# Local attention, step stream of four engines: heads turned behind the query projection, output product last, lengths inverted within the step, ScalarE copies all of Y

## The chip, the cores and the metric

The kernel runs on the eight cores of one Trainium2 chip. Cores 0 to 3 (one die) work on the first element of the batch, cores 4 to 7 on the second. The time of a run is the device time of its slowest core, in microseconds (us). The profile is one execution, recorded on its slowest core, here core 6.

## The reference, cut to what matters

The network has four levels of attention, cross-attention and a feed-forward layer, each with a residual and a layer norm. The change lies in one of these twelve layers, the feed-forward layer of level 1, which is itself a stack of six local-attention transformers (512 tokens of width 128, 16 heads of 64):

```
for i in range(6):
    x = attn_layer(shift_tokens(x), Wqkv[i], q_scale[i], k_scale[i], Wo[i]) + x
    x = ffn_layer(shift_tokens(x), ln_g[i], ln_b[i], W1[i], b1[i], W2[i], b2[i]) + x

attn_layer: q, k = l2norm(q) * qs, l2norm(k) * ksc     # lengths per head
            q, k = rotated by position                 # cos, sin, xpos scale
            attn = softmax(q k^T * 8 + mask)           # own window of 32 and the one before
            out  = (attn v) @ Wo
ffn_layer:  xn = layer_norm(x);  a, gate = split(xn @ W1 + b1)
            a * gelu(gate) @ W2 + b2
```

## The kernel before, in words

`l1_ffn` (from L1756) computes the six transformers as one stream. A unit is one tile of 128 tokens of one depth: 24 units. The stage holds 27 steps, and in step s four units are at work: a = s is projected, squared and rotated; b = s − 1 has its heads turned and its scores taken; c = s − 2 has its probabilities scaled and turned, applied to the windows and projected out; e = s − 3 goes through the feed-forward layer. In steps 24 to 26 there is no a any more, then no b, then no c.

Each engine runs its own hand-written list of calls per step, strictly in that order: TensorE (L2001 to L2033), ScalarE (L2100 to L2136), DVE (L2220 to L2251), GpSimd (L2287 to L2298), and SyncE issues the loads of the next depth's weights (L1822 to L1838). Nothing plans the order; the engines meet at counting semaphores only (`wait_ge`, `then_inc`). An instruction that waits holds everything behind it on its engine.

What the calls do, by line:

- `project` (TensorE, L1851): queries (kind 0) or keys (kind 1) of a tile into banks 0 and 1; it waits until the rotation before it has read these banks (`rotated`), and for `x_shifted`, the tokens of the depth before.
- `make_square` (ScalarE, L2047), `sum_squares` (DVE, L2172), `root_lengths` (ScalarE, L2041), `invert_lengths` (DVE, L2143, L2145): the l2 norms. `take_rotations` (DVE, L2165 to L2167): cosine and sine parts from the banks. `add` (GpSimd, L2273) sums the two parts, `scale` (GpSimd, L2268) multiplies by the inverted lengths.
- `turn_heads` (TensorE, L1903) and `copy_heads` (ScalarE, L2072): four transposed pieces, two of queries and two of keys. `scores` (TensorE, L1914, L1920) into banks 2 and 3; `take_max` (DVE, L2196, L2198), `take_exp` (ScalarE, L2095).
- `sum_probs` (DVE, L2149, L2151, L2153): sum, reciprocal, multiplication of the probabilities. `turn_probs` (L1936), `copy_probs` (L2086), `turn_windows` (L1876), `copy_windows` (L2062), `apply` (L1952) in two halves r, each into banks 6 and 7; `copy_y` empties bank 6 on ScalarE (L2090) and bank 7 on DVE (L2202). `project_out` (L1962): sixteen products into one quarter of bank 5; `add_attention` (DVE, L2215 to L2218).
- Feed-forward: `centre` (L1968), `square_centre` (L2057, L2058), `variance` (L1973), `root_std` (L2066), `invert_std` (L2180), `spread_std` (L1977), `gain_norm` (L2184), `shift_norm` (L2076), `widen` (L1988, into banks 2 and 3, which `scores` uses too), `take_gelu` (L2081), `gate` (L2190), `narrow` (L1998), `add_ffn` (L2207), and on GpSimd `shift` (L2281, L2283), which writes the shifted tokens for the next depth.
- `value_products` (L1867) and `copy_products` (L2051, L2176), in the first two tiles of each depth: the value and output weights multiplied, for `project_out`.
- `bring` (L2098): a one-element activation that makes ScalarE load the table of the function that comes next.

Of the kernel before, what the change touches and what calls it, by code (L numbers as in the profile page):

```python
# [18 lines left out]
P = 128  # L19
# [25 lines left out]
WIN = 32  # L45
# [1710 lines left out]
def l1_ffn(core):  # L1756
# [7 lines left out]
    with ExitStack() as mem:  # L1764
# [10 lines left out]
        prob, turned, xwin, y = sb([P, INNER], "prob"), sb([P, WC, P], "turned"), sb([P, PER_TILE, P], "windows"), sb([P, H16, P], "y")  # L1775
# [5 lines left out]
        with core.stage("cleared", "narrowed", "shifted") as (block, cleared, narrowed, shifted):  # L1781
# [13 lines left out]
            def _(act):  # L1795
# [9 lines left out]
            max_taken, probs_ready, probs_summed, sums_inverted, probs_scaled, probs_turned, probs_copied, y_done, y_copied_a, y_copied_v, projected, \  # L1805
# [5 lines left out]
                "probs_turned", "probs_copied", "y_done", "y_copied_act", "y_copied_dve", "projected", "middle_ready", "middle_added", "centred",  # L1811
# [29 lines left out]
        def _(pe):  # L1841
# [13 lines left out]
            def value_products(d, r):  # L1855
                if d and r == 0:
                    pe.wait_ge(values_loaded, 32 * d)
                if d:
                    pe.wait_ge(y_copied_a, 2 * (TILES * d + r - FFN + 1))
                    pe.wait_ge(y_copied_v, 2 * (TILES * d + r - FFN + 1))  # L1860
                elif r:
                    pe.wait_ge(product_copied_a, 1)
                    pe.wait_ge(product_copied_v, 1)
# [6 lines left out]
            def turn_windows(u):  # L1870
                if u >= 2:
                    pe.wait_ge(x_added, u - 1)
# [7 lines left out]
            def turn_heads(u, i):  # L1880
# [3 lines left out]
                if i == 0:  # L1884
                    if tile(u + 1) < 2 and live(u + 1):
                        pe.wait_ge(product_copied_a, 2 * depth(u + 1) + tile(u + 1) + 1)
                    elif live(u - 2):
                        pe.wait_ge(y_copied_a, 2 * (u - 1))
                elif i == 1:
                    if tile(u + 1) < 2 and live(u + 1):  # L1890
                        pe.wait_ge(product_copied_v, 2 * depth(u + 1) + tile(u + 1) + 1)
                    elif live(u - 2):
                        pe.wait_ge(y_copied_v, 2 * (u - 1))
                elif i == 2:
                    if live(u - 1):
                        pe.wait_ge(windows_copied, u)
                    if live(u - 3):
                        pe.wait_ge(x_added, u - 2)
                else:
                    pe.wait_ge(heads_copied, 4 * u + 1)  # L1900
                bank = (6, 7, 4, 6)[i]
# [22 lines left out]
            def turn_probs(u, i):  # L1924
                if i == 0:
                    pe.wait_ge(probs_scaled, u + 1)
                    if live(u + 1):
                        pe.wait_ge(heads_copied, 4 * (u + 1) + 2)
                    elif live(u - 1):
                        pe.wait_ge(y_copied_v, 2 * u)  # L1930
                elif live(u + 1):
                    pe.wait_ge(heads_copied, 4 * (u + 1) + 3)
                else:
                    pe.wait_ge(windows_copied, u + 1)
                for c in range(4):
                    mm = nc.tensor.transpose(core.bank((7, 4)[i])[:, P * c:P * c + P], prob[:, P * (4 * i + c):P * (4 * i + c) + P], core.const["ident"])  # L1936
                mm.then_inc(probs_turned, 1)

            def apply(u, r):
                if r == 0:  # L1940
                    pe.wait_ge(probs_copied, 2 * u + 2)
                    if live(u + 1):
                        pe.wait_ge(heads_copied, 4 * (u + 1) + 4)
                    elif live(u - 1):
                        pe.wait_ge(y_copied_a, 2 * u)
                else:
                    pe.wait_ge(y_copied_a, 2 * u + 1)
                    pe.wait_ge(y_copied_v, 2 * u + 1)
                for j in range(2 * r, 2 * r + 2):
                    for odd in range(2):  # L1950
                        half = slice(D64 * odd, D64 * odd + D64)
                        mm = nc.tensor.matmul(core.bank(6 + odd)[:, BLK // 2 * (j % 2):BLK // 2 * (j % 2) + BLK // 2].rearrange("p (m q) -> p m q", m=WC),  # L1952
                                              xwin[half, j, :], turned[half, :, WIN * j:WIN * j + WIN], start=True, stop=True)
                mm.then_inc(y_done, 1)

            def project_out(u):
                pe.wait_ge(y_copied_a, 2 * u + 2)
                pe.wait_ge(y_copied_v, 2 * u + 2)
                if live(u - 1):
                    pe.wait_ge(gained, u)  # L1960
                for g in range(H16):
# [1054 lines left out]
```

## Time and profile before

| what | value |
|---|---|
| median of three runs | 1628.09 us (1594.34 to 1635.82) |
| the profiled execution's own time | 1615.05 us |
| its span on core 6 | 1613.2 us (other cores 1599.6 to 1611.9) |
| busy over the whole span | TensorE 76%, DVE 53%, ScalarE 47%, GpSimd 18% |
| mean granted TensorE clock, core 6 | 0.829 of full |

The stage of the change is rather more than a third of the span. Shares over the whole span are means over twelve layers with different limits, so the rows further down are taken from this stage alone. "Granted clock" is the share of full speed that TensorE was given.

### The profile page before, as it was taken

The numbers are of one execution on the slowest core, as the hardware profiler recorded it, in microseconds if no ns is written. First come the engines' busy times: TensorE is split into PE (matmuls) and PEld (weight loads), VectorE is DVE, ScalarE is ACT, GpSimd is POOL, SyncE is SP. The second block draws the span as 40 slices with busy tenths as digits, with TensorE's granted clock in tenths as the row PEclk, the third lists the DMA queues.
The fourth block names the chain that finished last, engine by engine and source line by source line (L and its number), as shares of the span: only waits on it lengthen the run. The fifth ranks groups of instructions, "written<-read, shape, count | busy, mean of one in ns | idle before, by whom it ended". The sixth has DMA issues, their size and how long they took to land. (4 is left out here: it accounts for less than half of the span.)

```text
span 1613.2 us, 26970 instructions; the slowest of 8 cores (1599.6 to 1613.2 us)
## 1 busy us (share of the span) xinstructions
PE 1226.2 (76%) x9908; PEld 884.8 (55%) x9908; DVE 851.3 (53%) x2004; ACT 751.2 (47%) x1468; POOL 294.8 (18%) x195
## 2 busy tenths in 40 slices
PE   4896889965979668878888787887735587968864
PEld 1784656643556456666666666665622344635843
DVE  4432435545834466666666666666324595434342
ACT  3212331125856355655556556565423585714342
POOL 1310000000000353443434435344000000001010
PEclk8775778866979689999899999999855698968895
DMA  2000053001000201010000100000017620400000
GB/s 54 11 1 1 1 182 114 1 20 59 1 1 1 70 1 31 27 44 27 15 31 27 45 28 15 2 1 2 1 44 202 204 73 2 161 0 1 1 1 2
DMA packets 42131, 60.75 MB, mean 38 GB/s; under 512 B 7207, under 2 KB 33569, under 8 KB 40689
## 3 DMA queue, kind: packets, MB, share of 16 engines
q1 hardware_dynamic: 40769, 58.51, 11.7%
q8 instruction: 81, 1.33, 0.3%
q10 hardware_dynamic: 1232, 0.50, 0.1%
q14 instruction: 49, 0.40, 0.1%
HBM read 47.93 MB, written 11.08 MB: 37 GB/s over the span
## 5 line engine op out<-in xcount | busy, mean ns | idle before, releaser
L2273 POOL TENSOR_TENSOR rows<-rows,sined 128x1024 f32<-128x1024 f32 x48 | 113.1, 2357 | 163.6 <-DVE sined L2167 163.6
L1962 PE MATMUL ps<-y,Wvo 128*128 128x128 f32 x768 | 106.1, 305 | 47.1 <-issue 44.2
L2268 POOL TENSOR_TENSOR rows<-rows,lengths 128x1024 f32<-128x1024 f32 x48 | 112.9, 2373 | 125.8 <-issue 103.7
L1525 PE MATMUL ps<-work,prob 128*128 128x128 f32 (+1 forms) x768 | 124.4, 289 | 15.0 <-ACT prob L1563 8.5
L1962 PEld LDWEIGHTS ps<-y,Wvo 128*128 128x128 f32 x768 | 102.2, 218 | 51.2 <-issue 51.1
L1525 PEld LDWEIGHTS ps<-work,prob 128*128 128x128 f32 (+1 forms) x768 | 98.2, 151 | 56.4 <-ACT prob L1563 33.9
L1851 PE MATMUL ps<-Wqk,shifted 128*128 128x512 f32 x192 | 96.2, 626 | 12.2 <-DVE sined L2167 8.9
L1589 DVE TENSOR_REDUCE top<-ps 128x1 f32<-128x512 f32 (+1 forms) x128 | 72.7, 581 | 61.6 <-PE ps L1516 61.5
L2047 ACT ACTIVATE square<-ps 128x1024 f32<-128x1024 f32 x48 | 49.2, 1024 | 104.9 <-PE ps L1851 104.9
L1436 POOL MEMSET values<- 77x1024 f32 (+1 forms) x3 | 3.7, 1233 | 498.9 <-PEq L145 498.9
L1563 ACT ACTIVATE prob<-ps,top 128x154 f32<-128x154 f32 (+1 forms) x192 | 83.7, 495 | 20.6 <-DVE top L1589 20.1
L2098 ACT ACT_TABLE_LOAD x72 | 92.4, 1283 | 1.3
L2165 DVE TENSOR_TENSOR rows<-ps,table 128x1024 f32<-128x1024 f32 x48 | 58.5, 1218 | 64.2 <-ACT square L2047 64.1
L1516 PE MATMUL ps<-keys,queries 72*128 72x512 bf16 x128 | 53.8, 430 | 42.8 <-DMA keys<-keys_parts 25.4
L1490 ACT COPY turned<-ps 128x512 f32<-128x512 f32 (+1 forms) x128 | 73.8, 578 | 22.4 <-PE ps L1525 22.0
L1952 PE MATMUL ps<-turned,windows 64*128 64x256 f32 x384 | 54.4, 400 | 27.6 <-DVE y L2202 21.2
L2090 ACT COPY y<-ps 128x512 f32<-128x512 f32 x48 | 28.1, 586 | 89.5 <-PE ps L1952 89.4
L1903 PE MATMUL ps<-work,rows 128*128 128x128 f32 x384 | 60.7, 314 | 10.1 <-POOL rows L2268 9.3
L1280 ACT ACTIVATE gated<-ps 128x512 f32<-128x512 f32 x36 | 21.5, 598 | 92.0 <-PE ps L1237 92.0
L1952 PEld LDWEIGHTS ps<-turned,windows 64*128 64x128 f32 x384 | 34.7, 186 | 50.9 <-ACT turned L2086 24.4
L2215 DVE TENSOR_TENSOR middle<-ps,work 64x128 f32<-64x128 f32 x24 | 6.8, 282 | 103.2 <-PE ps L1962 103.2
L1903 PEld LDWEIGHTS ps<-work,rows 128*128 128x128 f32 x384 | 51.5, 162 | 15.4 <-POOL rows L2268 11.8
(548 smaller groups left out, 2777.1 us busy)
## 6 DMA issues: line engine op xcount, KB each, us to landing
relative<-rows SPq DMA_DIRECT2D x32, 288.0 KB, 5.0
window<-relative SPq DMA_DIRECT2D x16, 512.0 KB, 6.7
Wqk<-in_L_ffn_Wqk SPq DMA_DIRECT2D x6, 1024.0 KB, 5.1
WvT<-in_L_ffn_WvT SPq DMA_DIRECT2D x6, 512.0 KB, 3.6
Wo<-in_L_ffn_Wo SPq DMA_DIRECT2D x6, 512.0 KB, 4.5
gate<-in_L_ffn_gate SPq DMA_DIRECT2D x9, 256.0 KB, 7.4
up<-in_L_ffn_up SPq DMA_DIRECT2D x9, 256.0 KB, 7.7
down<-in_L_ffn_down SPq DMA_DIRECT2D x9, 256.0 KB, 9.2
```

What stands on the lines that cost most here:

```text
L1490: copy(turned[:, quad % 2, h % QUAD:h % QUAD + G, :, P * t:P * t + P], turned_at(i)).then_inc(done, 1)
L1525: mm = nc.tensor.transpose(turned_at(i)[:, g, k, :], prob[:, i % PR, g, a:a + m], core.const["ident"])
L1563: ins = nc.scalar.activation(prob[:, i % PR, g, :], src[:, g, :], ACT.Exp, bias=top[:, i % PR, g:g + 1])
L1589: nc.vector.reduce_max(best, score(i), AX, negate=True).then_inc(max_found, 1)
L1851: mm = nc.tensor.matmul(core.bank(half), xs[:, depth(s) % 2, WIN + P * tile(s):WIN + P * tile(s) + P], Wqk[:, depth(s) % 2, first:first + ...
L1903: mm = nc.tensor.transpose(core.bank(bank)[:, P * c:P * c + P], rows[:, (2 * u + side) % 4, P * (4 * part + c):P * (4 * part + c) + P], co ...
L1952: mm = nc.tensor.matmul(core.bank(6 + odd)[:, BLK // 2 * (j % 2):BLK // 2 * (j % 2) + BLK // 2].rearrange("p (m q) -> p m q", m=WC), xwin[ ...
L1962: mm = nc.tensor.matmul(small(0), Wvo[:, depth(u) % 2, g, :], y[:, g, :], start=(g == 0), stop=(g == H16 - 1))
L2098: nc.scalar.activation(core.spare[:, 0:1], core.const["cols"][:, 0:1], func)
L2165: nc.vector.tensor_tensor(out, a, tab(0, 0, D64), ALU.mult)
L2268: nc.gpsimd.tensor_tensor(a, a, per_head(lengths[:, u % 2, kind, :]), ALU.mult).then_inc(scaled, 1)
L2273: nc.gpsimd.tensor_tensor(a, a, sined[:, kind, :], ALU.add).then_inc(added, 1)
```

## The change

The same operations are computed; what changes is their order on each engine, the banks and waits that this order needs, who copies Y, and two buffer sizes. By engine:

- TensorE: `turn_heads(b, ·)` moves up behind `project(a, 0)`; `value_products` and `project(a, 1)` follow `variance`; `widen` moves behind `turn_probs`; `turn_windows` is now done for b, a step earlier, right ahead of `scores(b)`, into one of two window buffers; `project_out` stays last and starts with the even heads as soon as these are copied.
- ScalarE: `root_lengths` is done for a at the end of its own step; `copy_y` copies both banks; a table load is brought in ahead of `root_lengths` and one ahead of `take_exp`.
- DVE: `sum_probs` is cut in two, with the first rotation between the sum and `scale_probs`; the maximum and its subtraction are cut apart with `invert_lengths(a)` and `add_ffn` between; its Y copies are gone.
- GpSimd: `scale(a, 0)` and `scale(a, 1)` follow the additions of the same step, with `shift(e)` between them.

The two new functions are halves of old ones: `scale_probs` has the reciprocal and the multiplication of `sum_probs`, `subtract_max` the second operation of `take_max`. `core.bring_table` is the small activation of `bring`, with a column of its own each time (hence the wider `spare`).

```diff
-prob, turned, xwin, y = ..., sb([P, PER_TILE, P], "windows"), ...
+prob, turned, xwin, y = ..., sb([P, 2, PER_TILE, P], "windows"), ...
...
 def value_products(d, r):
-    if d: pe.wait_ge(y_copied_a, ...); pe.wait_ge(y_copied_v, ...)
+    if d or r: pe.wait_ge(heads_copied, 4 * (TILES * d + r - SCORES) + 3)
...
 def turn_windows(u):
-    if u >= 2: pe.wait_ge(x_added, u - 1)
+    pe.wait_ge(heads_copied, 4 * u + 4)
...
 def turn_heads(u, i):
-    bank = (6, 7, 4, 6)[i]
+    bank = (4, 6, 7, 4)[i]
...
 def apply(u, r):
     if r == 0:
         pe.wait_ge(probs_copied, 2 * u + 2)
+        pe.wait_ge(windows_copied, u + 1)
     else:
         pe.wait_ge(y_copied_a, 2 * u + 1)
-        pe.wait_ge(y_copied_v, 2 * u + 1)
+        pe.wait_ge(y_copied_b, 2 * u + 1)
...
 def project_out(u):
-    pe.wait_ge(y_copied_a, 2 * u + 2); pe.wait_ge(y_copied_v, 2 * u + 2)
-    for g in range(H16): matmul(..., start=(g == 0), stop=(g == H16 - 1))
+    for odd in range(2):
+        pe.wait_ge(y_copied_b if odd else y_copied_a, 2 * u + 2)
+        for g in range(odd, H16, 2): matmul(..., start=(g == 0), stop=(g == H16 - 1))
...
 # one step, TensorE
 project(a, 0)
-value_products(a); centre(e); turn_windows(c); variance(e); spread_std(e)
-turn_heads(b, 0..3); widen(e); turn_probs(c, 0..1); project(a, 1)
-apply(c, 0); scores(b); apply(c, 1); narrow(e); project_out(c)
+turn_heads(b, 0..1); centre(e); turn_heads(b, 2..3); variance(e)
+value_products(a); project(a, 1); spread_std(e); turn_probs(c, 0..1); widen(e)
+apply(c, 0); turn_windows(b); scores(b); apply(c, 1); narrow(e); project_out(c)
...
 # one step, ScalarE
-root_lengths(b); make_square(a, 0); copy_products(a); square_centre(e); copy_windows(c)
-root_std(e); bring(Gelu); copy_heads(b, 0..1); shift_norm(e); copy_heads(b, 2..3)
-take_gelu(e); bring(Exp); copy_probs(c, 0..1); make_square(a, 1)
-copy_y(c, 0); copy_y(c, 1); take_exp(b); bring(Sqrt)
+make_square(a, 0); copy_heads(b, 0..1); square_centre(e); copy_heads(b, 2..3)
+root_std(e); bring_table(Gelu); copy_products(a); make_square(a, 1); shift_norm(e)
+copy_probs(c, 0..1); take_gelu(e); copy_y(c, 0); bring_table(Sqrt); copy_windows(b)
+root_lengths(a); copy_y(c, 1); bring_table(Exp); take_exp(b); bring_table(Sqrt)
...
 # one step, DVE
-invert_lengths(b); sum_probs(c); copy_products(a); invert_std(e); take_rotations(a, 0)
-gain_norm(e); sum_squares(a, 0); gate(e); take_rotations(a, 1); copy_y(c, 0)
-sum_squares(a, 1); take_max(b); copy_y(c, 1); add_ffn(e); add_attention(c)
+sum_probs(c); take_rotations(a, 0); scale_probs(c); invert_std(e); copy_products(a)
+gain_norm(e); sum_squares(a, 0); take_rotations(a, 1); gate(e); sum_squares(a, 1)
+take_max(b); invert_lengths(a); add_ffn(e); subtract_max(b); add_attention(c)
...
 # one step, GpSimd
-scale(b, 0); scale(b, 1); add(a, 0); [make_table]; add(a, 1); shift(e)
+add(a, 0); [make_table]; add(a, 1); scale(a, 0); shift(e); scale(a, 1)
 def shift(u, s):
-    pool.wait_ge(added, 2 * min(u + FFN + 1, STEPS))
+    pool.wait_ge(scaled, min(2 * s + 1, 2 * STEPS))
...
-core.spare = sb([P, 64], "spare")
+core.spare = sb([P, 160], "spare")
```

(The lists of a step stand here one call after the other, without the conditions that leave a call out at the ends of the stream or outside the first two tiles of a depth; the lists are in the listing above line by line.)

## Rows read from the trace of the kernel before

**Rows 1.** Busy time by engine (instructions), TensorE clock, DMA, one undisturbed step.

```profile
873.70:897.70 24.00, 18.89 (x253) 14.31 (x252) 16.29 (x26) 14.20 (x26) 12.51 (x8) 1.00 0.08 24
```

**Rows 2.** That step in order of time: start, length, engine, line, operation, count [idle].

```profile
873.76 1.88 PE L1851 MATMUL ps<-Wqk,shifted 128*128 128x512 f32 x4
...
875.51 4.74 POOL L2268 TENSOR_TENSOR rows<-rows,lengths 128x1024 f32<-128x1024 f32 x2 [4.53 <-issue]
...
876.49 0.25 DVE L2151 RECIPROCAL sums<-sums 128x16 f32<-128x16 f32 x1
...
876.77 1.72 DVE L2153 TENSOR_TENSOR prob<-prob,sums 128x1024 f32<-128x1024 f32 x1
...
878.48 1.20 DVE L2165 TENSOR_TENSOR rows<-ps,table 128x1024 f32<-128x1024 f32 x1
...
878.62 0.49 PE L1977 MATMUL ps<-work,std 128*128 128x128 f32 x2 [0.99 <-DVE std L2180]
...
880.96 2.36 POOL L2273 TENSOR_TENSOR rows<-rows,sined 128x1024 f32<-128x1024 f32 x1 [0.71 <-DVE sined L2167]
...
883.44 0.86 DVE L2190 SCALAR_TENSOR_TENSOR prod<-ps,vec,gelu 128x128 f32<-128x128 f32 x3 [1.24 <-ACT gelu L2081]
...
883.87 1.88 PE L1851 MATMUL ps<-Wqk,shifted 128*128 128x512 f32 x4
...
886.85 1.23 DVE L2165 TENSOR_TENSOR rows<-ps,table 128x1024 f32<-128x1024 f32 x1 [2.54 <-ACT square L2047]
...
887.00 0.61 PE L1914 MATMUL ps<-band,ident 128*128 128x512 bf16 x2
...
887.54 1.48 PE L1920 MATMUL ps<-keys,queries 64*32 64x64 f32 x128
...
890.01 1.14 PE L1952 MATMUL ps<-turned,windows 64*128 64x256 f32 x8 [0.99 <-DVE y L2202]
...
893.29 0.68 DVE L2202 COPY y<-ps 128x512 f32<-128x512 f32 x1
...
894.08 3.81 PE L1962 MATMUL ps<-y,Wvo 128*128 128x128 f32 x32 [2.07 <-issue]
```

**Rows 3.** Groups by line over the stage: busy us, mean ns | idle before.

```profile
L2098 ACT ACT_TABLE_LOAD x66 | 84.7, 1283 | 1.2
...
L2172 DVE TENSOR_REDUCE lengths<-square 128x16 f32<-128x1024 f32 x48 | 57.9, 1206 | 0.0
...
L2196 DVE TENSOR_REDUCE top<-ps 128x16 f32<-128x1024 f32 x23 | 27.9, 1213 | 0.0
...
L2184 DVE TENSOR_TENSOR hold<-ps,hold 128x128 f32<-128x128 f32 x22 | 6.1, 277 | 0.6 <-PE ps L1977 0.6
```

**Rows 4.** One line's instructions: shortest, median, longest in ns; first, last start.

```profile
L2268 POOL TENSOR_TENSOR rows<-rows,lengths x48: 1900/1904/2889, 552.2 to 1126.0; 128x1024 f32<-128x1024 f32 x48
...
L2153 DVE TENSOR_TENSOR prob<-prob,sums x24: 1224/1718/1720, 572.0 to 1148.0; 128x1024 f32<-128x1024 f32 x24
```

**Rows 5.** TensorE alone in order of time, stage start, four steps, stage end.

```profile
533.59 3.75 PE L1851 MATMUL ps<-Wqk,shifted 128*128 128x512 f32 x4 [3.24 <-PEq L145]
...
594.41 1.88 PE L1851 MATMUL ps<-Wqk,shifted 128*128 128x512 f32 x4
...
674.43 3.58 PE L1903 MATMUL ps<-work,rows 128*128 128x128 f32 x16
...
690.25 5.44 PE L1962 MATMUL ps<-y,Wvo 128*128 128x128 f32 x32 [2.07 <-issue]
...
1098.44 1.88 PE L1851 MATMUL ps<-Wqk,shifted 128*128 128x512 f32 x4
...
1160.30 3.81 PE L1962 MATMUL ps<-y,Wvo 128*128 128x128 f32 x32
```

**Rows 6.** Busy time and granted clock in two-microsecond stretches of a slowed step.

```profile
674.00:676.00 2.00, 1.90 (x10) 1.90 (x11) 2.00 (x4) 1.43 (x3) 1.74 (x1) 0.61 0.00 0
...
678.00:680.00 2.00, 2.00 (x21) 2.00 (x20) 0.39 (x2) 1.86 (x5) 2.00 (x2) 1.00 0.00 0
```

More of the change, by code:

```diff
@@ L1952, in apply @@
                         mm = nc.tensor.matmul(core.bank(6 + odd)[:, BLK // 2 * (j % 2):BLK // 2 * (j % 2) + BLK // 2].rearrange("p (m q) -> p m q", m=WC),
[L1953 removed]
+                                              xwin[half, u % 2, j, :], turned[half, :, WIN * j:WIN * j + WIN], start=True, stop=True)
                 mm.then_inc(y_done, 1)
             def project_out(u):
[L1957 to L1958 removed]
                 if live(u - 1):
                     pe.wait_ge(gained, u)
[L1961 to L1962 removed]
+                for odd in range(2):
+                    pe.wait_ge(y_copied_b if odd else y_copied_a, 2 * u + 2)
+                    for g in range(odd, H16, 2):
+                        mm = nc.tensor.matmul(small(0), Wvo[:, depth(u) % 2, g, :], y[:, g, :], start=(g == 0), stop=(g == H16 - 1))
                 mm.then_inc(projected, 1)
@@ L2019, in _ @@
                 if live(e):
-                    widen(e)
+                    variance(e)
+                if live(a):
+                    if tile(a) < 2:
+                        value_products(depth(a), tile(a))
+                    project(a, 1)
+                if live(e):
+                    spread_std(e)
                 if live(c):
@@ L2061, in copy_windows @@
                 act.wait_ge(windows_turned, u + 1)
-                nc.scalar.copy(xwin, four(4)).then_inc(windows_copied, 1)
+                nc.scalar.copy(xwin[:, u % 2], four(4)).then_inc(windows_copied, 1)
             def root_std(u):
@@ L2085, in copy_probs @@
                 act.wait_ge(probs_turned, 2 * u + i + 1)
-                nc.scalar.copy(turned[:, 4 * i:4 * i + 4, :], four((7, 4)[i])).then_inc(probs_copied, 1)
+                nc.scalar.copy(turned[:, 4 * i:4 * i + 4, :], four(6 + i)).then_inc(probs_copied, 1)
             def copy_y(u, r):
                 act.wait_ge(y_done, 2 * u + r + 1)
-                nc.scalar.copy(y[:, 0::2, 2 * WIN * r:2 * WIN * r + 2 * WIN].rearrange("p m (j q) -> p j m q", j=2),
-                               core.bank(6).rearrange("p (j m q) -> p j m q", j=2, m=WC)).then_inc(y_copied_a, 1)
+                for odd, done in ((0, y_copied_a), (1, y_copied_b)):
+                    nc.scalar.copy(y[:, odd::2, 2 * WIN * r:2 * WIN * r + 2 * WIN].rearrange("p m (j q) -> p j m q", j=2),
+                                   core.bank(6 + odd).rearrange("p (j m q) -> p j m q", j=2, m=WC)).then_inc(done, 1)
             def take_exp(u):
@@ L2123, in _ @@
                 if live(e):
-                    take_gelu(e)
-                    bring(ACT.Exp)
+                    root_std(e)
+                    core.bring_table(ACT.Gelu)
+                if live(a):
+                    if tile(a) < 2:
+                        copy_products(depth(a), tile(a))
+                    make_square(a, 1)
+                if live(e):
+                    shift_norm(e)
                 if live(c):
@@ L2221, in _ @@
                 a, b, c, e = s, s - SCORES, s - VALUES, s - FFN
-                if live(b):
-                    invert_lengths(b)
                 if live(c):
                     sum_probs(c)
+                if live(a):
+                    take_rotations(a, 0)
+                if live(c):
+                    scale_probs(c)
+                if live(e):
+                    invert_std(e)
                 if live(a) and tile(a) < 2:
                     copy_products(depth(a), tile(a))
-                if live(e):
-                    invert_std(e)
-                if live(a):
-                    take_rotations(a, 0)
                 if live(e):
@@ L2296, in _ @@
                     add(a, 1)
+                    scale(a, 0)
                 if live(e):
-                    shift(e)
+                    shift(e, s)
+                if live(a):
+                    scale(a, 1)
             pool.wait_ge(scaled, 2 * STEPS)
```

128 lines of the change are left out of this document (48 added, 80 removed).

## The prediction

> **What bounds the kernel now.** The change touches one stage, the local-attention layers, so I read TensorE's timeline over that stage first. It runs from the first projection at 533.59 us to the end of the last output product at 1164.1 (1160.30 + 3.81); from step 3 to step 23 twenty steps take 1098.44 − 594.41 = 504.0 us, 25.2 us each [rows 5]. Then I read busy time in one undisturbed step: in 24.0 us TensorE is busy 18.9, DVE 16.3, ScalarE 14.2, GpSimd 12.5 [rows 1]. No engine is full. TensorE comes nearest and stands idle for some five microseconds, so the order of waits bounds the step.
>
> The timeline of that step shows the order [rows 2]. GpSimd scales both sides of the previous tile only once the step has begun (875.51, 4.74 us), so the four head turns cannot all start before 880.25; behind them in TensorE's queue stand the wide products, the turned probabilities and the key projection, at 883.87. From there the path is serial: squares, rotation at 886.85, DVE's Y copy, which `apply(c, 1)` waits for (0.99 idle at 890.01), maximum, subtraction, DVE's second Y copy at 893.29. The output product starts at 894.08 after 2.07 us idle; the row calls that "issue", but the copy ended at 893.97.
>
> The last 1.2 us of the mean step are the weight products and the clock. The output product takes 3.81 us in the step above and 5.44 in another [rows 2, 5]; eight of the twenty steps show the longer form. In six others the sixteen head turns take 3.58 us [rows 5] while the granted clock is 0.61, and it is back at 1.00 at 678 [rows 6]: the lower of the two levels, 1.2 instead of 2.4 GHz, granted behind a stretch where TensorE was often idle. That makes fourteen falls in twenty steps.
>
> **The change part by part, as one step's path.** I put the key projection behind the heads, with t = 0 at the query projection's first matmul.
>
> Made at 1.88; from a projection's start to its rotation's start is 886.85 − 883.87 = 2.98, squares and hand-overs included. From a rotation's start to the addition on GpSimd is 880.96 − 878.48 = 2.48 [rows 2]. So the first rotation runs from 2.98 to 5.4, and both `add(a, 0)` on GpSimd and the key projection start at 5.5. Heads and centring fit before that, since `scale(b, ·)` was done a step earlier: this takes the 4.74 us of GpSimd off the front of the step.
>
> New on DVE: `scale_probs` now follows the first rotation. Its reciprocal takes 0.25, its multiplication starts at 876.77 − 876.49 = 0.28 behind it [rows 2], so at 5.6, 0.1 to 0.15 us behind the start of `add(a, 0)`. What that meeting costs is the one large unknown. In the old step the multiplication met two GpSimd scalings: alone it takes 1.22 us, there 1.72; the first scaling kept its 1.90, the second took 2.85 [rows 2, 4]. A mere sharing of speed would have lengthened the first scaling as well, and did not; the DVE operation ended at 878.49, 1.08 behind the first scaling's end at 877.41. So each waited for the other's end. The two ends: DVE first, ending at 6.8 with the addition late; or GpSimd first (2.36 us, to 7.8), ending at 7.8 + 1.1 = 8.9. I take the second, as the addition is released earlier, if only just.
>
> The Trainium skill, SBUF — State Buffer, "Who interferes with whom", says that a DVE instruction with two SBUF inputs and a GpSimd one that reads SBUF fully block each other, and the first to start keeps the ports for its whole instruction. By that rule the step is the 22.0 us below; by an added 0.5 us as in the old step it would be about 20.6. The rows, with the first scaling unslowed, stand on the rule's side.
>
> Onward: `invert_std`, spread at 9.03 (0.13 behind), 0.49, `gain_norm` 0.28, done 9.9; `sum_squares(a, 0)` 1.21, then the second rotation 11.0 to 13.4, `gate` 0.86 to 14.2 [rows 2, 3]. The scores wait for `gated` (their banks are shared) and take 889.02 − 887.00 = 2.0, to 16.3. `apply(c, 1)` 1.14, Y copy on ScalarE, taken at DVE's 0.68 for the same shape, and the output product begins at 18.1; its 3.81 overlap the next projection by 0.16, which gives 21.8 [rows 2]. With 0.2 for the gaps called issue: **22.0 us**.
>
> What is hidden. ScalarE gains two Y copies (1.2 to 1.4) and a fourth table load (1.28, plus 0.2 for the small activation) [rows 2, 3]: 14.2 + 2.9 = 17.1 of 22; the added load sits between the first Y copies and `apply(c, 1)`, where ScalarE would stand waiting. If that cover went, the late Y copy would add up to 1.5. DVE gives up two copies of 0.68. `invert_lengths(a)` now stands behind `take_max(b)` on DVE, and the whole scaling behind it: scores 16.3, maximum 1.21, `scale(a, 0)` 1.90 [rows 3, 4], with an estimated 0.5 for floor and inverse and 0.7 for the shift: 20.7. The next projection waits for that shift at 21.8, so 1.1 us are spare; `scale(a, 1)` ends at 22.6, and its turn comes at 24.7. The weight products fill an idle stretch before the key projection; their copies cost DVE about 0.7 while spread runs. They lengthen a step by 0 to 0.4; I take 0.1. The values' DMAs on SP are issued some 5 us later in a step, and are wanted nearly four steps on. The second window buffer, the other banks and the larger `spare` cost nothing on the path.
>
> Clock: the 2.07 us gap before the output product goes. TensorE now has a thin stretch from 4 to 9 us (1.9 us of projection and little else), so I take a fall in every second step rather than 0.7 a step. One costs 1.6 at the output product (5.44 − 3.81); slower spread, turned probabilities and wide products delay the scores by about the same. Mean step 22.0 + 0.1 + 0.7 = **22.8**.
>
> Sum: 20 × (25.2 − 22.8) = 48. Filling: in the old run the first projection of step 3 starts 60.8 us after that of step 0; early scaling and a key projection not queued behind the probabilities give an estimated 8. Steps 23 to 25 took 1164.1 − 1098.4 = 65.7 [rows 5]; with no projections in the last two, and no addition to meet, I estimate 22.8, 17.5 and 14.5: 11 less. Together 67 us off the profiled execution's 1615.05 (its span 1613.2): **1548 us**. The median of the runs shown, 1628.09, lies 13 us above that execution, so this is 4 to 5% down either way. Without a fall of the clock it is 1532, with one in every step 1564.
>
> **The rivals.**
>
> *DVE gets there first* (or the multiplication costs its 1.22 to 1.72). Against it: GpSimd's release precedes by 0.1 us. For it: GpSimd's operations may take longer to reach their data. Then the next limit is spread behind the key projection at 7.5, sums at 8.0 to 9.4, second rotation to 11.9: step 20.4, with products and fewer falls 20.8: 20 × 4.4 + 21 = 109 off, **1506**.
>
> *The clock falls at least once in every step, deeper than above.* Heads are sixteen turns in a row, then comes the thin stretch. The low clock covering the key projection (1.88 against 3.75 at the stage's start [rows 5]) and then the spread would give 24.2: 20 + 16 = 36 off, **1579**. Against it: the low clock at 674 rose again at 678 behind a stretch in which TensorE did almost only head turns [rows 5, 6], so these do count as work. The Trainium skill, TensorE: Matmul & The Clock Gate, "Part 4: PE-mode transpose", says that transposes do not count as busy in the same way and the full clock does not come on for them; by that the fall would come in each step. The trace differs here.
>
> *A wait I have not seen takes the gain*, such as the shift behind `scale(a, 0)`: 1.1 us are spare; at 3.5 us late the step is as long as before and the change worth 0 to 1.5%: **1605**.
>
> *Slower: TensorE never gets its clock back.* If the thin stretch held it at the lower level through the step, the products would take 1.43 (5.44/3.81) to 2 times (3.75/1.88) as long; 18.9 us of busy time become about 28, step 28.5, and 20 × 3.3 more: **1680**. It decides once the mean step passes 25.2 + 21/20, about 26.2. Against it: the fall at 674 was over by 678 with nothing but ordinary work behind it [rows 6].
>
> **Chances and range.** Forecast 0.53, DVE first 0.24, clock in every step 0.13, hidden wait 0.07, slower 0.03. About 2% is what a measurement of this kernel tells from no change. Faster by over 2%: the first three, less a part of the third, 0.88; within 2% 0.09; slower 0.03. The range reaches from a little under the second case to the third: 1498 to 1585.
>
> **What would show it.** The multiplication in `scale_probs` at 2.5 us or more, ending 1.1 behind `add(a, 0)`, and spread waiting for DVE: the forecast; at 1.2 to 1.7 with a longer addition: the first rival. Output product with no idle ahead, at 3.8; scaling on GpSimd at 1.9 each; no wait on `shifted`. Steps near 22 us. Wrong: a step over 24, or an idle TensorE ahead of the next query projection.

## The result, and the profile after

The changed kernel takes 1525.99 us (median of four runs, three of them 1524.57 to 1526.16). The kernel before took 1594.34 to 1635.82 beside it. Executions in the slower of two states, in which the cores of one die or of both have a lower clock, are left out of the comparisons here and further down (1591.8 after, 1628.09 and 1635.82 before). Ratio 0.950, 95% interval 0.933 to 0.966: faster by some 5%. The forecast was 1548.

The profiled execution took 1526.16 us, its span on core 3 is 1524.4. First, how a step looks now: the busy time of one undisturbed step (step, then TensorE, weight loads, DVE, ScalarE, GpSimd with their counts, granted clock, DMA share, GB/s).

```profile
814.89:836.60 21.71, 18.89 (x253) 14.16 (x252) 16.75 (x24) 16.46 (x31) 12.60 (x9) 1.00 0.10 27
```

TensorE has the same 18.89 us of work as in [rows 1], with the same 253 matmuls; the step is 21.71 instead of 24.00, so all of the difference is idle time. ScalarE is 2.3 us busier.

The same step in order of time shows the two things that the forecast turned on (start, length, engine, line, operation, count, idle before and what ended it):

```profile
814.89 1.88 PE L1851 MATMUL ps<-Wqk,shifted 128*128 128x512 f32 x4
...
817.86 1.22 DVE L2156 TENSOR_TENSOR rows<-ps,table 128x1024 f32<-128x1024 f32 x1 [0.71 <-ACT square L2035]
...
820.34 1.99 PE L1851 MATMUL ps<-Wqk,shifted 128*128 128x512 f32 x4 [0.61 <-DVE sined L2158]
820.36 2.34 POOL L2260 TENSOR_TENSOR rows<-rows,sined 128x1024 f32<-128x1024 f32 x1 [4.49 <-DVE sined L2158]
...
820.48 3.31 DVE L2144 TENSOR_TENSOR prob<-prob,sums 128x1024 f32<-128x1024 f32 x1
...
823.92 0.49 PE L1964 MATMUL ps<-work,std 128*128 128x128 f32 x2 [1.59 <-DVE std L2171]
...
825.78 1.21 DVE L2156 TENSOR_TENSOR rows<-ps,table 128x1024 f32<-128x1024 f32 x1
...
829.11 0.59 PE L1905 MATMUL ps<-band,ident 128*128 128x512 bf16 x2 [0.20 <-DVE prod L2181]
...
831.04 1.13 PE L1939 MATMUL ps<-turned,windows 64*128 64x256 f32 x8
...
832.92 1.90 POOL L2255 TENSOR_TENSOR rows<-rows,lengths 128x1024 f32<-128x1024 f32 x1 [2.30 <-DVE lengths L2134]
832.95 3.81 PE L1949 MATMUL ps<-y,Wvo 128*128 128x128 f32 x32
...
836.60 1.88 PE L1851 MATMUL ps<-Wqk,shifted 128*128 128x512 f32 x4
```

The multiplication in `scale_probs` (L2144) starts 0.12 behind the addition on GpSimd (L2260), takes 3.31 where it took 1.72 in [rows 2], and ends at 823.79, 1.09 behind the addition's end at 822.70. GpSimd paid in its turn, off the path: its next operation, one of those that make the rotation table, took 1.26 to 1.32 in the kernel before, and up to 2.29 here, where the multiplication's last 1.09 us run beside it (shortest, median, longest in ns):

```profile
L2248 POOL TENSOR_TENSOR table<-base,gains x12: 1262/1324/2286, 514.9 to 911.7; 128x512 f32<-128x512 f32 x12
```

TensorE's spread (L1964) then waits 1.59 for DVE: the largest wait of the step. The output product (L1949) has none ahead of it any more; the 2.07 of [rows 2] are gone, and GpSimd's scalings are 1.90 each.

The waits of TensorE over the twenty steps, added up, say where the time came from (what waited, on what: us in total, times, longest). Before, on core 6, 594 to 1098 us:

```profile
PE ps L1962 <- issue: 40.8, 20, 2.1
PE ps L1952 <- DVE y L2202: 18.1, 19, 1.1
PE ps L1977 <- DVE std L2180: 17.2, 20, 1.0
```

After, on core 3, 568 to 1010 us:

```profile
PE ps L1964 <- DVE std L2171: 26.3, 20, 1.6
PE ps L1960 <- ACT hold L2046: 7.2, 20, 0.4
PE ps L1911 <- issue: 6.2, 4, 1.9
PE ps L1851 <- DVE sined L2158: 6.1, 10, 0.6
```

With the smaller rows of the two views the sums are 93.5 and 49.9: 43.6 us of waiting less. The other 18.7 of the 62.3 between the two (504.0 − 441.7) are instructions that no longer run at the lower clock. That share belongs to the slowest core: core 6 has fourteen falls before, while core 3 has five, and goes from 494.5 to 441.7 in the twenty steps. Two groups over the whole stage carry them, the output product, 106.1 us before, and the head turns, 60.7:

```profile
L1949 PE MATMUL ps<-y,Wvo 128*128 128x128 f32 x768 | 91.4, 277 | 0.7 <-ACT y L2079 0.7
...
L1894 PE MATMUL ps<-work,rows 128*128 128x128 f32 x384 | 55.7, 279 | 7.1 <-POOL rows L2255 5.8
```

Against [rows 5], by the same marks: first projection to step 3 took 53.9 us instead of 60.8, twenty steps 441.7 (568.60 to 1010.27, 22.08 each) instead of 504.0, the last three 55.7 instead of 65.7. From core 6 of one execution to core 3 of the other the stage is 79.2 us shorter; on core 3 in both it is 69.8, on core 6 in both 82.1.

The executions also differ outside the stage. An unchanged layer ahead of it had another clock (20 us of that layer, core 3, columns as above; first before, then after):

```profile
260.00:280.00 20.00, 20.00 (x80) 12.69 (x80) 10.82 (x31) 4.05 (x7) 0.00 (x0) 0.81 0.02 5
```

```profile
260.00:280.00 20.00, 20.00 (x96) 12.82 (x95) 13.09 (x38) 4.78 (x8) 0.00 (x0) 1.00 0.14 43
```

That is worth some 17 us of the first projection's 533.59 to 514.7, and isn't the change's: on another chip, where this layer ran at 1.00 in every kernel that was traced (the changed one, and the old one with the one call of experiment 7 moved), the changed kernel took 1524.32 us against 1601.42, ratio 0.951 (0.947 to 0.954). So the change itself is worth about 77 us.

### The profile page after: what moved, and what is told of

Read it like the earlier page. It is cut to its first block and busy times, and to the rows that moved or that the text cites. A ratio compares the mean times of both kernels' runs of the same rounds, so it can differ in the third digit from the quotient of the medians.

```text
span 1524.4 us, 27005 instructions; the slowest of 8 cores (1500.2 to 1524.4 us)
## 1 busy us (share of the span) xinstructions
PE 1185.5 (78%) x9908; PEld 846.7 (56%) x9908; DVE 857.1 (56%) x1956; ACT 797.4 (52%) x1559; POOL 277.8 (18%) x195
## 5 line engine op out<-in xcount | busy, mean ns | idle before, releaser
L2260 POOL TENSOR_TENSOR rows<-rows,sined 128x1024 f32<-128x1024 f32 x48 | 113.0, 2354 | 217.5 <-DVE sined L2158 217.5
L1589 DVE TENSOR_REDUCE top<-ps 128x1 f32<-128x512 f32 (+1 forms) x128 | 72.7, 580 | 62.3 <-PE ps L1516 62.1
L2255 POOL TENSOR_TENSOR rows<-rows,lengths 128x1024 f32<-128x1024 f32 x48 | 91.1, 1901 | 60.2 <-DVE lengths L2134 58.5
L1563 ACT ACTIVATE prob<-ps,top 128x154 f32<-128x154 f32 (+1 forms) x192 | 83.7, 495 | 21.3 <-DVE top L1589 20.8
L1949 PE MATMUL ps<-y,Wvo 128*128 128x128 f32 x768 | 91.4, 277 | 0.7 <-ACT y L2079 0.7
L1949 PEld LDWEIGHTS ps<-y,Wvo 128*128 128x128 f32 x768 | 87.6, 192 | 2.7 <-ACT y L2079 1.1
L1490 ACT COPY turned<-ps 128x512 f32<-128x512 f32 (+1 forms) x128 | 73.8, 578 | 22.8 <-PE ps L1525 22.4
L2079 ACT COPY y<-ps 128x512 f32<-128x512 f32 x96 | 51.6, 589 | 58.4 <-PE ps L1939 58.4
L2144 DVE TENSOR_TENSOR prob<-prob,sums 128x1024 f32<-128x1024 f32 x24 | 75.3, 3139 | 0.8
L1894 PE MATMUL ps<-work,rows 128*128 128x128 f32 x384 | 55.7, 279 | 7.1 <-POOL rows L2255 5.8
L1851 PEld LDWEIGHTS ps<-Wqk,shifted 128*128 128x128 f32 x192 | 34.2, 198 | 46.7 <-issue 28.3
L1894 PEld LDWEIGHTS ps<-work,rows 128*128 128x128 f32 x384 | 44.2, 142 | 26.4 <-POOL rows L2255 10.1
L2163 DVE TENSOR_REDUCE lengths<-square 128x16 f32<-128x1024 f32 x48 | 57.9, 1206 | 0.0
```

Of the source, the lines that this page charges most:

```text
L1490: copy(turned[:, quad % 2, h % QUAD:h % QUAD + G, :, P * t:P * t + P], turned_at(i)).then_inc(done, 1)
L1563: ins = nc.scalar.activation(prob[:, i % PR, g, :], src[:, g, :], ACT.Exp, bias=top[:, i % PR, g:g + 1])
L1589: nc.vector.reduce_max(best, score(i), AX, negate=True).then_inc(max_found, 1)
L1851: mm = nc.tensor.matmul(core.bank(half), xs[:, depth(s) % 2, WIN + P * tile(s):WIN + P * tile(s) + P], Wqk[:, depth(s) % 2, first:first + ...
L1894: mm = nc.tensor.transpose(core.bank(bank)[:, P * c:P * c + P], rows[:, (2 * u + side) % 4, P * (4 * part + c):P * (4 * part + c) + P], co ...
L1949: mm = nc.tensor.matmul(small(0), Wvo[:, depth(u) % 2, g, :], y[:, g, :], start=(g == 0), stop=(g == H16 - 1))
```

## The experiments

Four chips were used, and in the first group (the first four kernels) that layer ran at 0.81 on all cores but two in each of experiments 3 and 4, which adds some 17 us to every total. Totals are therefore compared within a group only, steps across them. Groups: the first four; the next four; the two after; the last two. "Step" is the common step without weight products.

**1. GpSimd's addition made to wait for the probabilities.** To the changed kernel:

```diff
 def add(s, kind):
     pool.wait_ge(rotated, 2 * s + kind + 1)
+    if kind == 0 and live(s - VALUES):
+        pool.wait_ge(probs_scaled, s - VALUES + 1)
```

> The changed kernel with one wait more: GpSimd's add(a, 0) waits until scale_probs of the step is done, so that the two no longer overlap and DVE goes first. Theory (the two block each other, and GpSimd, first by 0.1 us, holds DVE's multiplication up from 1.22 to 3.31 us, on the path): the multiplication takes 1.2 us again, spread no longer waits for DVE, the addition starts 1.2 us later and nobody waits for it; the common step falls from 21.7 to about 20.4 us, the total by some 25 us to about 1500. Rival (the multiplication is slow for another reason, or lies off the path): it stays above 3 us or the step stays at 21.7 us. A third outcome, if GpSimd's later addition is itself on the path: the multiplication is short and the step stays above 21 us.

Measured: step 20.0, mean of twenty 20.4 to 20.7; 1513.43 us against 1539.27 for the kernel of experiment 4, which has the changed kernel's step. The timeline of one step:

```profile
653.90 1.99 PE L1851 MATMUL ps<-Wqk,shifted 128*128 128x512 f32 x4 [0.61 <-DVE sined L2158]
654.04 1.22 DVE L2144 TENSOR_TENSOR prob<-prob,sums 128x1024 f32<-128x1024 f32 x1
...
655.41 2.36 POOL L2262 TENSOR_TENSOR rows<-rows,sined 128x1024 f32<-128x1024 f32 x1 [5.97 <-DVE prob L2144]
...
655.72 0.38 PE L1964 MATMUL ps<-work,std 128*128 128x128 f32 x2
```

With an addition that starts 1.5 us later the multiplication takes 1.22 instead of 3.31, the spread waits for nothing, and the step loses 1.7. So the 3.31 came from the meeting, and the meeting set the step. This is the forecast's first rival made true on purpose, and its 20.4 was 0.4 too much.

**2. The scaling of the probabilities back ahead of the rotation.**

```diff
     sum_probs(c)
+    scale_probs(c)
 if live(a):
     take_rotations(a, 0)
-if live(c):
-    scale_probs(c)
```

> The changed kernel with one of its moves undone: scale_probs stands ahead of the first rotation again, directly behind the sum of the probabilities. Theory (the move behind the rotation made it meet add(a, 0) and cost the step 2 us; ahead of the rotation it meets nothing, as scale(a, 1) has ended by then): the multiplication takes 1.2 us, the first rotation starts about 0.8 us later, spread waits for the key projection alone; step about 20.8 us, total 15 to 20 us below the changed kernel. Rival (the move was what made the step short, since the first rotation heads the path): the rotation's delay is not made good and the step is 22 us or more.

Measured: step 20.7, mean 21.1 to 21.6 on six cores and 22.2 on two; 1527.70 us against 1539.27 for experiment 4. Here too the multiplication takes 1.22 at 840.50, with the addition at 844.13; but the rotation starts behind it, the key projection waits 1.35 us for it where it waited 0.61, and some falls of the clock come back (five in twenty steps on core 3, four to eight by core). Either order that keeps the two operations apart has a shorter common step than the changed kernel and a lower total; to let GpSimd wait is the cheaper one.

**3. The old kernel with its second Y copy ahead of the maximum.**

```diff
+if live(c):
+    copy_y(c, 1)
 if live(b):
     take_max(b)
-if live(c):
-    copy_y(c, 1)
```

> The kernel before with one line moved: DVE's second Y copy goes ahead of the maximum and its subtraction. Theory (the 2.07 us gap ahead of the output product was that copy standing behind 2.4 us of DVE work, and the clock's falls at the output product came with the gap): the gap closes to under 0.5 us, the common step falls from 24.0 to about 22.1 us, the output product keeps its 3.8 us in nearly all steps, and the total falls by 40 to 50 us against the kernel before: over half of the whole change's gain with one line. Rival (the gap only hides a later wait, on the shifted tokens or on the lengths): the step falls by less than 1 us and the wait shows up ahead of the next query projection or ahead of the head turns.

Measured: step 22.8, mean 22.9 to 23.1; 1575.45 us, ratio 0.973 (0.970 to 0.976). Its two groups over the stage:

```profile
L1962 PE MATMUL ps<-y,Wvo 128*128 128x128 f32 x768 | 93.7, 282 | 0.9 <-DVE y L2202 0.9
...
L1903 PE MATMUL ps<-work,rows 128*128 128x128 f32 x384 | 63.3, 328 | 9.1 <-POOL rows L2268 8.3 <-ACT Wvo L2051 0.8
```

The gap ahead of the output product is gone (0.9 in total) and the product is nearly always at full clock, 282 ns (one of twenty is slow); in nine of the twenty steps the head turns are slow (328 ns on the mean of the stage). So this single swap in the old order gives about half of the whole gain. The moves that give the other half were not tried one by one.

**4. The odd Y copies back on DVE** in the changed kernel, behind `gate` and behind `take_max`.

```diff
 def copy_y(u, r):                      # ScalarE: bank 6 alone
-    for odd, done in ((0, y_copied_a), (1, y_copied_b)): ...
+    nc.scalar.copy(y[:, 0::2, ...], core.bank(6)...).then_inc(y_copied_a, 1)
...
+def copy_y(u, r):                      # DVE
+    dve.wait_ge(y_done, 2 * u + r + 1)
+    nc.vector.tensor_copy(y[:, 1::2, ...], core.bank(7)...).then_inc(y_copied_b, 1)
```

> The changed kernel with the odd half of Y copied on DVE again: the first copy behind gate, the second behind take_max. Theory (the order brought the gain, not the engine that copies): DVE has 0.7 us to spare at each place, since the scores, not the copies, head the path there; the step stays within 0.5 us of 21.7 us and the total within 10 us of the changed kernel. Rival (taking the copies off DVE was what paid): the step grows by 0.7 to 1.4 us, the total by 15 to 30 us.

Measured: step 21.7, mean 22.0 to 22.1; 1539.27 us. The same step as in the changed kernel: which engine copies Y is worth nothing here; where the copies stand in the order is what counts, as experiment 3 shows.

**5. The changed kernel again**, unaltered, as the mark for the kernels beside it.

> The changed kernel once more, unaltered, beside the three others. Expected by all theories: 21.7 us in the common step of the stage, 22.0 to 22.1 as the mean of twenty steps, the multiplication in scale_probs at 3.3 us; the total moves only with what the other layers take in this execution (1525 to 1548 us).

Measured: 1524.32 us, step 21.7, mean 21.96 to 22.12.

**6. Experiment 1, and the windows turned ahead of the widening.**

```diff
     turn_probs(c, 1)
+if live(b):
+    turn_windows(b)
 if live(e):
     widen(e)
 ...
 if live(b):
-    turn_windows(b)
     scores(b)
```

> The first experiment (GpSimd's add(a, 0) behind scale_probs) with one more move: TensorE turns the windows of b ahead of the wide products instead of behind apply(c, 0). Theory (in the first experiment the path behind the key projection is TensorE's own queue: it idles 0.6 us ahead of the wide products for the normalised tokens, and the windows' 0.95 us stand between apply and scores): the windows fill the idle 0.6 us, scores start 0.5 to 0.6 us earlier, step 19.4 to 19.6 instead of 20.0 us, total about 10 us below the first experiment. Rival (the scores wait for gated, which comes from the second rotation): the step stays at 20.0 us.

Measured: step 19.9, mean 20.4 to 20.6; **1487.25 us**, ratio 0.928 (0.925 to 0.932), 37 us below the changed kernel on the same chip. Nearly all of it is experiment 1's; the move itself gave 0.1 and not the expected half microsecond, because the scores wait for `gate` (DVE, L2182) all the same:

```profile
661.81 0.59 PE L1905 MATMUL ps<-band,ident 128*128 128x512 bf16 x2 [0.22 <-DVE prod L2182]
```

**7. The old kernel with its lengths inverted at the end of the step before.**

```diff
-if live(b):
-    invert_lengths(b)
 ...
     add_ffn(e)
+if live(a):
+    invert_lengths(a)
```

> The kernel before with one call moved: DVE inverts the lengths ahead of add_attention, at the end of the step before, so that GpSimd scales some 2.7 us earlier. Theory of the prediction (GpSimd's 4.74 us at the head of the step hold the head turns up until 880.25): heads go by 0.6 to 1.4 us earlier, the multiplication in scale_probs no longer meets the scaling and takes 1.2 instead of 1.7 us, the common step falls from 24.0 to between 22.8 and 23.4 us. Rival (the heads stand behind spread_std and DVE's three probability operations anyway, and the long idle stretches lie elsewhere): the multiplication shortens, but the step falls by less than 0.5 us; the Y copy's gap of 2.07 us stays as it is.

Measured: step 23.6 instead of 24.0, mean 24.7 to 24.9; 1594.97 us, ratio 0.997 (0.994 to 1.000). GpSimd's scaling now starts ahead of the projection (868.38 against 870.72), and the sixteen head turns run without a break and at full clock in all twenty steps on every core, but the wait is only handed on to the end of the step:

```profile
850.42 2.12 PE L1903 MATMUL ps<-work,rows 128*128 128x128 f32 x16
...
865.61 5.27 PE L1962 MATMUL ps<-y,Wvo 128*128 128x128 f32 x32 [2.07 <-issue]
```

**8. The gap put back into the changed kernel**: the output product waits for the maximum to be subtracted.

```diff
 def project_out(u):
+    if live(u + 1):
+        pe.wait_ge(max_taken, u + 2)
```

> The changed kernel with one wait more: the output product waits until DVE has subtracted the maximum, which gives TensorE an idle gap ahead of it as in the kernel before (1.6 us by the trace of the changed kernel, 2.07 us there). Theory (the clock fell because of that gap): besides the 1.6 us of the gap, so 23.3 to 23.4 us in the undisturbed step, the output product takes 5.4 instead of 3.8 us in a third to a half of the steps, mean step 23.9 us or more. Rival (the clock fell in the kernel before because of idle time summed over the whole step, of which the gap was only a part): the output product stays at 3.8 us nearly everywhere, mean step 23.3 to 23.7 us.

Measured: step 23.4, mean 24.1 to 24.7; 1583.31 us, 59 above the changed kernel. Core 0, one such product and the granted clock within it:

```profile
610.97 5.44 PE L1951 MATMUL ps<-y,Wvo 128*128 128x128 f32 x32 [1.62 <-DVE prob L2193]
```

```profile
613.00:615.00 2.00, 2.00 (x13) 2.00 (x12) 0.00 (x0) 0.57 (x2) 0.88 (x1) 0.60 0.00 0
```

A gap of 1.62 adds 1.7 to the step, and in four to nine of the twenty steps, by core, the lower clock returns in the output product behind it, with the 5.44 us of [rows 5]. In the changed kernel there is one such product on the eight cores together, in a step with a hole (experiments 11 and 12). So the falls at this place belong to the gap.

**9. Experiment 6, and DVE's stream put otherwise**: `take_rotations(a, 0); invert_std; scale_probs; sum_squares(a, 0); copy_products; gain_norm; take_rotations(a, 1)`.

> The kernel of the run before last but one (add waits for the step's probabilities to be scaled, windows turned ahead of the widening) with VectorE's stream put as: first rotation, inverse deviations, scaling of the probabilities, squares of the query, products, gain, second rotation. Theory: with the scaling ahead of the squares the add starts earlier and the second rotation begins about 0.45 us sooner; the step falls from 19.9 us to between 19.5 and 19.7, 20 steps save 4 to 8 us, total about 1480 where that kernel took 1487. Rival: TensorE's own queue sets the step by now; it stays at 19.9 us and the total within 3 us of that kernel's.

Measured: step 19.9, 20.8 with weight products (20.4 to 20.6 in experiment 6), mean 20.6 to 20.7; 1497.44 us, ratio 0.933 (0.927 to 0.939). The theory fell. The second rotation does start 0.5 earlier (8.53 behind the projection instead of 9.03), but `gate`, 11.36 behind the projection in both, now waits for the gelu, that is for TensorE's widening:

```profile
807.19 1.60 PE L1975 MATMUL ps<-xn,W 128*128 128x128 f32 x12
...
809.07 0.86 DVE L2182 SCALAR_TENSOR_TENSOR prod<-ps,vec,gelu 128x128 f32<-128x128 f32 x3 [0.41 <-ACT gelu L2070]
```

The step is bound by TensorE's order here, with the windows' turn now ahead of the widening. Experiment 6 stays the best version.

**10. One more pair of table loads on ScalarE**, 1.48 us a step, to try the cover on which the forecast put the added load at nothing.

```diff
     copy_y(c, 0)
+    core.bring_table(ACT.Exp)
     core.bring_table(ACT.Sqrt)
```

> The changed kernel with one more pair of table loads on ScalarE (the exponential's and back), 1.48 us a step, ahead of the copy of the windows. By the prediction's cover (ScalarE waits about 1.1 us for TensorE ahead of the second copy of Y): 0.4 us of the pair shows, the step goes from 21.7 to 22.1 us and the total 8 to 10 us up. Rival, that ScalarE's stream sets the step and nothing covers the pair: 23.2 us and 30 to 35 us up. Third: other waits cover all of it, the step stays at 21.7.

Measured: step 22.1 on every core, mean 22.3 to 22.6; 1531.44 us. In the changed kernel ScalarE waits 1.10 us for TensorE ahead of the second Y copy (first row, after); with the pair it doesn't (second row):

```profile
832.22 1.07 ACT L2079 COPY y<-ps 128x512 f32<-128x512 f32 x2 [1.10 <-PE ps L1939]
```

```profile
834.07 1.06 ACT L2079 COPY y<-ps 128x512 f32<-128x512 f32 x2
```

1.48 − 1.10 = 0.38, and 0.4 is what the step grew by. The cover is real and just as large as the row says.

**11 and 12. More instructions ahead of TensorE's stream.** In the changed kernel, three steps in a row (the seventh to the ninth of the twenty, on all cores) take 23.3 to 23.9 us (the seventh 25.2 on cores 5 and 7, where the clock also falls), with a hole near the end of the scores:

```profile
718.50 0.30 PE L1911 MATMUL ps<-keys,queries 64*32 64x64 f32 x4 [1.86 <-issue]
742.11 0.30 PE L1911 MATMUL ps<-keys,queries 64*32 64x64 f32 x4 [1.63 <-issue]
765.68 0.30 PE L1911 MATMUL ps<-keys,queries 64*32 64x64 f32 x4 [1.60 <-issue]
```

No semaphore is named as waited for, and the granted clock is 1.00 in these three. To see whether it goes with the step's work, 32 or 96 small matmuls, which the next ones overwrite, were put into the first scores:

```diff
 def scores(u):
     ...
+    if u == 0:
+        for _ in range(32):            # 96 in the second
+            nc.tensor.matmul(core.bank(2)[:, 0:64], ident, band[:, 0, 0:64], start=True, stop=True)
```

> The changed kernel with 32 more small matmuls (and their weight loads) on TensorE in the first step's scores alone, which the later ones overwrite: every later instruction of TensorE stands 32 pairs further on in its stream, and no step computes anything else. Question: the holes of 1.6 to 1.9 us inside the scores of the steps 9 to 11, after which 4 of 128 matmuls remain. Theory, that a hole is bound to a place in TensorE's instruction stream: it now comes 32 matmuls earlier, with 36 of 128 remaining, or leaves the scores. Rival, that it is bound to the step's work (its data, the other engines, the transfers of that time): it stays in steps 9 to 11 with 4 remaining. Step elsewhere 21.7 us and the total within 5 us of the changed kernel's by both.

> The same with 96 more pairs. Theory of the place in the stream: 100 of 128 remain behind the hole, or the hole leaves the scores and falls where something covers it or not; the steps 9 to 11 then need not be the long ones. Rival of the step's work: steps 9 to 11 stay at 23.6 us with 4 remaining. Step elsewhere 21.7 us.

Measured: 1523.23 and 1525.63 us, other steps 21.7. Neither expectation came true as written. With 32 more the holes are in three other steps (the third to the fifth), with 96 more in three others again (the eleventh to the thirteenth):

```profile
633.05 0.30 PE L1914 MATMUL ps<-keys,queries 64*32 64x64 f32 x3 [1.45 <-issue]
```

```profile
806.08 0.30 PE L1914 MATMUL ps<-keys,queries 64*32 64x64 f32 x4 [1.73 <-issue]
```

So the step's own work doesn't make them: their place in TensorE's stream does. The kernels whose TensorE stream is that of the changed one (experiments 4, 5 and 10) have their holes in the same steps as it, although their steps come at other times.

The records can be counted. TensorE has 512 in a common step (250 matmuls, 250 weight loads, 12 semaphore instructions) and 544 or 545 in a step with weight products; four steps make 8 × 256 and 65 more. On core 0, counted from the first projection, the holes come ahead of these records:

| kernel | records | beyond a multiple of 256 |
|---|---|---|
| changed | 4488, 5000, 5512 | 136, 136, 136 |
| 32 more matmuls | 2441, 2953, 3465 | 137, 137, 137 |
| 96 more matmuls | 6793, 7305, 7817 | 137, 137, 137 |

So a hole is tied to one place in every 256 records, and shows where that place falls into the scores. This accounts for both shifts: 32 matmuls with their weight loads are 64 records, the drift of four steps, and bring it four steps earlier; 96 are 192, which is 256 less 64, and bring it four steps later, at nearly the same matmul. The page of the changed kernel also has 81 transfers of 16 KB on an instruction queue, for 20,694 such records on core 3, which is one for every 256 (queue, packets, MB, share):

```profile
q8 instruction: 81, 1.33, 0.4%
```

That TensorE waits there for its own instructions is likely by these numbers, but no run shows it. The holes cost the changed kernel about 6 us.

## Why the forecast was right, and which steps were not

**The path and its meeting: right.** The forecast put the step on first rotation, `scale_probs` held up by the addition, spread, second rotation, gate, scores, output product: 22.0, measured 21.7 on every core. Without the 0.2 that it added for gaps the forecast's path comes to 21.8, so that these gaps are the part that did not show. The multiplication was put at 3.3 (5.6 to 8.9), measured 3.31, ending 1.09 behind the addition where 1.1 was read from the old step; experiment 1 takes the meeting away and 1.7 us with it. The Trainium skill, SBUF — State Buffer, "Who interferes with whom", states that such a pair block each other and that the first holds on for its whole instruction. The trace agrees: 3.31 beside the addition, 1.22 without it, and the addition, which came first, at its 2.34.

**The first rival's condition** (DVE first) missed by 0.12 us of start time; made true, it gave 20.0 instead of 20.4.

**The clock: wrong, the largest term that was mis-sized.** The forecast charged 0.7 a step for a fall in every second step, because of the thin stretch from 4 to 9 us. Measured: no fall on core 3 in the twenty steps (568.60 to 1010.27 us), two on the eight cores together (cores 5 and 7, both in a step with a hole), and every core's undisturbed steps are equal within 0.1. The stretch holds pieces of waiting of 0.36, 0.61 and 1.59 us, with the key projection and small products between them, and the granted clock stayed at 1.00. The price of a fall was right at the output product, 1.6 (25.0 against 23.4 in experiment 8). At the head turns it is less than the same that the forecast charged: the three steps of the kernel before that have such a fall alone take 24.6 to 25.1 against 24.0.

The step that failed is this: the forecast let the falls at the output product go with the gap, and read the others, in the head turns, as falls that a thin stretch would bring again wherever it stood. They have a wait of their own, too. Experiment 3 closes the gap and leaves the scaling late: slow head turns in eight to ten of the twenty steps, a slow output product in one or none. Experiment 7 scales early and leaves the gap: no slow head turn on any core, a slow output product in seven to nine steps. Experiment 8 brings back the gap alone, and with it slow output products alone. The changed kernel has neither wait. The fourteen were also those of core 6; cores 1 and 3 of the same execution have five, none of them in the head turns. (The forecast's "six others" is a slip: three of these six steps also have the long output product, as the one with 674.43 and 690.25 in [rows 5].) With no fall it gave 1532, a case it named and did not take.

The changed kernel has its turned heads right behind the first projection. The Trainium skill, TensorE: Matmul & The Clock Gate, "Part 4: PE-mode transpose", says that transposes do not count as busy in the same way; by that the second rival's fall would come in each step. No row here shows it: the sixteen turns take 2.4 us in each of the twenty steps on core 3, at a granted clock of 1.00.

**What was not foreseen:** the three steps with a hole, 0.3 on the mean (and on core 3 a smaller one, 1.16, in the first of the twenty). So the mean step came to 21.7 + 0.3 = 22.0 (22.08 on core 3), not 22.0 + 0.1 + 0.7 = 22.8; the 0.1 for the weight products did not show.

**What was hidden: right.** In the twenty steps no matmul waits for GpSimd's late scaling. The added table load and both Y copies lie in ScalarE's waits; experiment 10 measures to a tenth how much of this cover was left, and experiment 4 shows that DVE's freed time was worth nothing.

**The front of the step: over-weighted.** The first part of the forecast began with GpSimd's scaling, 4.74 us at the front of the step. Alone, moving it is worth 0.4 a step and the falls in the head turns (experiment 7), and next to nothing in the total (0.997), while the other half of the same paragraph, the Y copy behind the maximum, is worth 1.2 a step and the falls at the output product (experiment 3). Once the whole order is changed, both belong to it.

**Filling and end: right in size.** 6.9 against 8, 10.0 against 11.

**The sum.** 20 × (25.2 − 22.08) = 62.3, and 6.9 and 10.0: 79.2 against 67. The rest of the distance from 1548 to 1526 is not the stage: 18.9 us ahead of it, mostly the clock of the unchanged layer, less 9.3 behind it (1613.2 − 1164.1 = 449.1 before, 1524.4 − 1066.0 = 458.4 after). That last part is mostly a matter of which core is slowest: over the eight cores it is 445.3 to 450.7 before and 442.4 to 458.4 after. So part of the distance is luck against the forecast: with that layer at 0.81 once more, the total would have been some 17 us higher, 1543, within 5 of the forecast, although the forecast's stage was 12 us too long.

## What to carry to other kernels

Look in the timeline for a DVE operation that is longer than the shortest of its own line, and see what GpSimd began just ahead of it: where the one on the path loses, a wait on the other engine can be the gain (here 1.7 us a step, more than any later reordering). A gap in front of a long row of matmuls is paid twice where the row shows a lower granted clock behind it, so close that gap first: one swapped copy gave half of what the whole new order gave. A stretch in which an engine waits is a cover of just the length in its row, and can be tried by adding work to it.

## What the hardware showed unexpectedly

A DVE multiplication of 1.22 us became 3.31 beside a GpSimd addition of 2.34 that had begun 0.12 earlier, and the addition was not lengthened (2.34, against 2.36 in [rows 2]); GpSimd's next operation was, from 1.32 at most to 2.29.

An unchanged layer ran at a granted clock of 0.81 in some executions and chips and at 1.00 in others, for 17 us of the total: more than most single edits here.

TensorE paused, mostly for 1.3 to 1.9 us, inside a row of 128 small matmuls, in three steps in a row, always 136 or 137 records beyond a multiple of 256 in its stream (core 0); 32 added matmuls brought the pauses four steps earlier, 96 four steps later.
